# Order of the matrix products inside the attention's mix step: both full-array state products, then sixteen narrow products

**Profiler page.** How to read it: one execution, slowest core, us unless ns; L and a number is a source line. 1 busy time by engine, 2 the same in 40 slices (tenths; PEclk the granted TensorE clock), 3 DMA queues, 4 the chain that set the end, 5 groups by cost and what they waited for, 6 DMA issues and landing times.

```text
span 629.6 us, 14269 instructions
## 1 busy us (share of the span) xinstructions
PE 585.3 (93%) x5044; PEld 548.2 (87%) x5044; DVE 379.6 (60%) x1000; ACT 337.5 (54%) x889; POOL 308.1 (49%) x370
## 2 busy tenths in 40 slices
PE   5999999999989989739999999999999999999993
PEld 5998889789977776538899999999999999999993
DVE  4756668877765869745553736637457275473540
ACT  4687678546666756223464626537356274462530
POOL 6002222110545188534176967568575775767323
PEclk9999999999999999865999999999999999999998
DMA  7992012012313001121565171550824607333003
GB/s 206 276 320 90 12 41 89 4 60 68 118 39 104 23 22 35 52 79 56 181 197 106 47 222 18 176 108 22 236 26 144 140 1 246 38 89 54 10 7 42
DMA packets 44875, 59.89 MB, mean 95 GB/s; under 512 B 5184, under 2 KB 33424, under 8 KB 44816
## 3 DMA queue, kind: packets, MB, share of 16 engines
q1 hardware_dynamic: 37136, 49.28, 25.5%
q0 software_dynamic: 7680, 9.86, 9.2%
HBM read 41.07 MB, written 18.05 MB: 94 GB/s over the span
## 4 chain that ended last, share of the span: by engine, by line
PE 87%; DVE 5%; issue 3%; ACT 1%; another core or an unknown queue 1%; DMA 0%; DVEq 0%; POOL 0%; SPq 0%; POOLq 0%
PE ps L1928 49%; PE ps L1975 14%; PE ps L2150 3%; PE ps L2164 3%; PE ps L2109 3%; PE ps L1970 2%; PE ps L2054 2%; PE ps L2145 2%; PE ps L1949 1%; PE ps L2179 1%; PE ps L2157 1%; PE ps L2125 1%; PE ps L2072 1%; DVE sb_att L1698 1%; PE ps L2198 1%
## 5 line engine op out<-in xcount | busy, mean ns | idle before, releaser
L1928 PE MATMUL ps<-sb_xe_hi,sb_rounded 128*128 128x256 f32 (+1 forms) x1024 | 211.2, 299 | 0.2 <-DVE sb_dec L1433 0.2
L1928 PEld LDWEIGHTS ps<-sb_xe_hi,sb_rounded 128*128 128x128 f32 x1024 | 167.4, 190 | 3.0 <-issue 2.3
L1928 PE MATMUL ps<-sb_xe_lo,sb_rounded 128*128 128x320 f32 (+1 forms) x512 | 151.7, 296 | 0.0
L1928 PEld LDWEIGHTS ps<-sb_xe_lo,sb_rounded 128*128 128x128 f32 x512 | 97.2, 190 | 0.0
L1433 DVE TENSOR_TENSOR sb_dec<-ps,sb_gate 128x256 f32<-128x256 f32 (+1 forms) x121 | 55.2, 456 | 66.8 <-ACT sb_gate L1135 61.2
L1975 PE MATMUL ps<-sb_rounded,sb_h_hi 128*128 128x256 f32 x512 | 94.3, 285 | 0.0
L1135 ACT ACTIVATE sb_gate<-ps 128x256 f32<-128x256 f32 (+1 forms) x121 | 49.2, 406 | 71.8 <-PE ps L1928 70.9
L1975 PEld LDWEIGHTS ps<-sb_rounded,sb_h_hi 128*128 128x128 f32 x512 | 78.2, 189 | 0.0
L980 POOL DMA_INDIRECT out_rows<-sb_att,sb_s_token x40 | 61.8, 1545 | 28.1 <-DVE sb_att L1444 19.2
L1975 PE MATMUL ps<-sb_rounded,sb_h_lo 128*128 128x256 f32 x256 | 71.9, 281 | 0.0
L1463 DVE TENSOR_TENSOR sb_h_lo<-sb_dec,sb_h_hi 128x256 fp32r<-128x256 f32 x128 | 66.5, 520 | 1.9 <-ACT sb_h_hi L1398 1.1
(11 more groups left out here) (216 smaller groups left out, 1110.9 us busy)
## 6 DMA issues: line engine op xcount, KB each, us to landing
sb_x_in<-in_x SPq DMA_DIRECT2D x16, 512.0 KB, 4.8
sb_raw<-in_L_ffn_W SPq DMA_DIRECT2D x16, 512.0 KB
sb_x_in<-in_L_ffn_W SPq DMA_DIRECT2D x16, 512.0 KB
xe_rows<-sb_xr SPq DMA_DIRECT2D x3, 1457.5 KB, 14.2
sb_att<-xe_rows SPq DMA_DIRECT2D x32, 132.5 KB, 2.3
sb_xn<-in_L_ffn_W SPq DMA_DIRECT2D x8, 512.0 KB
sb_h<-in_L_ffn_W SPq DMA_DIRECT2D x8, 512.0 KB
out_rows<-sb_h SPq DMA_DIRECT2D x16, 128.0 KB, 2.1
```

The costliest lines, as they stand in the source:

```text
L1928: ins = pe.matmul(out_ap, lhs, rhs, start=(first and i == 0), stop=(last and i == n - 1))
```

**Timings so far.**

| | us |
|---|---|
| runs of the kernel | 639.4, 631.81, 635.37 |
| median | 635.37 |
| profiled execution: span from the first to the last instruction | 629.6 |
| profiled execution: its own time around that span | not recorded |
| TensorE, busy in the span | 585.3 (93%) |
| VectorE, ScalarE, GpSimd, busy | 379.6, 337.5, 308.1 |

**Computes.**

```python
def step(S, inp):
    q_t, k_t, v_t, gk_t = inp
    S = jnp.exp(gk_t)[..., None] * S + k_t[..., None] * v_t[..., None, :]
    o_t = jnp.einsum('bhdv,bhd->bhv', S, q_t) * SCALE
    return (S, o_t)
...
o = o * jax.lax.rsqrt(jnp.mean(o * o, axis=-1, keepdims=True) + EPS) * g_norm_w
o = o * (g * jax.nn.sigmoid(g))
o = o @ Wo
```

**Modification.** Inside the mix the loop over the halves is split in two: the first loop issues both state products, the second all sixteen narrow ones. `start` is True on the first state product alone. No wait, no signal, no operand and no other line changes; the number of products stays the same.

```diff
                     for hf in range(DT):
+                        pe.matmul(bank[:, hf * r:(hf + 1) * r], state[:, c % 2, hf, :] if c else state0[:, b % 2, hf, :],
+                                  zq[b % 2][:, hf, ST[c]:ST[c] + r], start=(hf == 0), stop=False, skip_group_check=True)
+                    for hf in range(DT):
                         cols = slice(hf * r, (hf + 1) * r)
-                        pe.matmul(bank[:, cols], state[:, c % 2, hf, :] if c else state0[:, b % 2, hf, :],
-                                  zq[b % 2][:, hf, ST[c]:ST[c] + r], start=True, stop=False, skip_group_check=True)
                         for e in range(2):
                             for j in range(4):
```

**Estimate beforehand.** TensorE's own instructions set the end from 55 to 175 us; VectorE is full from 240 to 256 us. 3.96 + 0.50 + 0.13 + 0 + 0.58 = 5.2 us off 635.4 gives 630.2 us; range 626.5 to 636.0.

**Outcome.** The edit saved 0.78% of the run time.

Over 20 runs of each, the changed kernel took 633.71 us (median; 628.15 to 640.98) and the kernel before 637.89 us. The ratio is 0.9922, with an interval from 0.9897 to 0.9946. The profiled execution of the changed kernel took 629.1 us, with a span of 627.4.

What follows compares the result with a forecast made beforehand.

Steps and rivals of the forecast that it cites:

- Two form changes fewer: In each mix on TensorE, two gaps go: 0.33 us saved for 128 tokens, 0.25 us for 32.
- Four records and 32 in a row keep their distances: In the mix, state records stay 0.11 us apart, first narrow one at 0.54 us, next step at 1.56 us.
- The bounds for a second pair or for cheaper narrow records: Saving per 128-token mix: 0.23 us if row distances are 0.21 us, 0.40 if further narrow records cost no more.
- Twelve long mixes in full, image 3's three long ones not at all: 128-token mixes of images 0 to 2 save 3.96 us; three between 240 and 252 us save 0.
- 5.2 us at the end: Sum of the mixes' savings that reach the kernel's end; 6.3 us with nothing hidden.
- The rival of the late readers: Steps behind the mix on ScalarE and VectorE come late, losing half of 5.2 us: 632.8 us; chance 0.20.
- The rival of the half clock: More TensorE idling between 240 and 256 us brings half clock at 246 us: 638.6 us; chance 0.07.
- More than the sum: All twenty mixes count, 6.3 us, and three stops inside mix.2.1 (2.4 us) don't recur: 626.7 us; chance 0.12.
- The level: Whole kernel: the three-run median of 635.4 us less 5.2 us gives 630.2 us; chance 0.55.

Runs made afterwards that it cites:

- crossing the halves: Kernel before in its old order, but the narrow products behind a state product are those of the other half: 639.98 us, ratio 1.001.
- the run of images 0 to 2 alone: New order only in the mixes of images 0, 1 and 2, against the kernel before: 636.39 us (ratio 0.9998), then 634.79 us (0.9972).
- image 3 alone: New order only in the five mixes of image 3, against the kernel before: 638.86 us, ratio 1.0017.
- the two cut kernels: Against the kernel before, each state product cut in two: four narrow products behind each piece, 657.3 us (1.0279); all pieces ahead of the narrow ones, 644.7 us (1.0102).

**Why the prediction was right.**

- *Two form changes fewer, 0.33 us a long mix, 0.25 a short one.* Right to 0.01 us in every undisturbed mix, and the mechanism is shown: crossing the halves left the gaps where they were, and six more changes of form cost 0.84 us a mix where 0.95 was worked out from the rows.
- *Four records and 32 in a row keep their distances.* Right: 0.11 for a state record, 0.54 to the first narrow one. The bounds for a second pair or for cheaper narrow records weren't needed.
- *Twelve long mixes in full, image 3's three long ones not at all.* The second half is right. In the changed kernel's trace the two waits of the earlier trace rows are longer (timeline of TensorE):

```profile
243.81 1.15 PE L2109 MATMUL ps<-sb_qm,sb_gk 32*128 32x256 f32 x16 [2.26 <-DVE sb_att L1698]
...
251.78 0.77 PE L2165 MATMUL ps<-sb_wo,sb_og 128*128 128x256 f32 x1 [2.84 <-DVE sb_og L1745]
```

  That is 0.8 and 0.3 us more idle, 1.1 against the 1.0 that the three mixes save. The first half was too generous: by 0.4 us in images 0 and 1, at `embed.2.0`, and by 1.7 in the run of images 0 to 2 alone, of which some 1 us has no known place.
- *5.2 us at the end.* At an equal clock 4.8 us (0.6 either way). In plain medians of the first twenty runs 4.2. That the total comes so near is in part luck: images 0 to 2, which were to bring 4.6 of it, brought 2.9 by themselves (0.8 either way), and what makes up the rest isn't known.
- *The rival of the late readers* was right in one place of 0.4 us. By the whole gain it was not right as a whole, though the 2.9 us of images 0 to 2 alone are near to the 2.6 that this rival left. Its sign, a span shorter by less than 3 us and a new wait before 230 us, is there in the pair of profiles (2.2 us), but most of what the span misses is lost in the first expert. ScalarE still waits for most mixes (line 2151 of the changed kernel, who waited for it):

```profile
  ACT sb_sq L1330: 12.9, 11
```

  which is less than the 18.8 us of the earlier trace rows, but in 11 of 20 mixes the reader is still idle when the mix ends.
- *The rival of the half clock.* The prediction called itself wrong if the clock was down before 255 us. It was, so by its own sign it failed; the sign was a bad one, since it took one execution for the kernel. The stretches were expected to come at 246 us; in the changed kernel's profile one came at 178 and one at 250. The kernel before, and the one with crossed halves, have such stretches too, so that the change isn't needed for them. Whether it makes them longer in the mean (0.9596 against 0.9630) stays open: kernels that gain little or nothing also lie below before (crossed 0.9605, image 3 alone 0.9609), with intervals of 0.003 to 0.004.
- *More than the sum.* The stops inside `mix.2.1` come in either kernel. That mix takes 5.31 and 3.95 us in the two profiles of the kernel before and 3.84, 4.03 and 5.56 (in part at half clock) in the three of the changed one: they neither go with the old order nor belong to the gain.
- *The level.* 630.2 was too low by 3.5 us, most of it because the median of three runs, 635.4, was 2.5 below that of twenty.

**What to carry to other kernels.**

Read distances between starts: a gap of the same size ahead of steps that share no data points to the array's form. Products can then be sorted by form within a step, and where the step in front has neither form, the product whose form the next step has is put last. A saving on TensorE counts where TensorE is never at rest, and in this case was waited away where VectorE was full. Where one kernel's runs differ by more than the effect, compare at an equal granted clock, say what the times show without that, and don't take one fast profile for the kernel.

**What the runs showed of the hardware that was not expected.**

- A change of form costs 0.20 us at full clock and 0.35 us at half: in the run with crossed halves `mix.3.0`, which ran at a granted clock of 0.50, has gaps of 0.350 to 0.352 us in place of 0.202 to 0.205. The weight loads show what is lost. Within a form a load starts 0.11 us ahead of its matmul; at a change it starts with it. Which of the two holds the other up, the trace doesn't tell. First mix of the kernel before, the loads beside the matmuls at 62.92 and 63.24 us of the earlier trace rows:

```profile
62.81 0.30 PEld L2145 LDWEIGHTS ps<-sb_zq,sb_state 128*128 128x128 f32 x2
63.24 0.11 PEld L2150 LDWEIGHTS ps<-sb_att,sb_vp 128*32 128x32 f32 x2
```

- Back from the 32*32 form to the full array it is 0.12 us, not 0.20. Behind the scores' last record (32*128) 0.30 us pass ahead of a state product and ahead of a narrow one alike, and the step behind a change of form has its second record 0.10 us later than the same step without a change ahead of it.
- The times of one kernel follow the mean granted clock, 0.41 us for each 0.001, and about two thirds of the variance within a kernel goes with it.
- In several profiles half clock in the middle of the kernel begins soon behind a stop of TensorE of some 1 us for which the profile names no cause. In the two cut kernels the stop inside `scores.1.0` ends at 117.36 and 121.94 us, and the clock is 0.51 from 118 to 122 us and 0.58 from 122 to 126. In the second profile of the kernel before, the stops of `mix.2.1` (1.2 us in all) stand ahead of the 0.57 from 207 to 211 us. Not every stop is followed by it: the first profile of the kernel before had 2.4 us of them there and kept its clock.
